# Two-layer graph network on one core: partial neighbour sums for 13 target tiles made in layer 1

### What is the reference?

```python
h = relu(layernorm(x))
ZU = einsum('nd,kdr->knr', h, U)                      # layer 1
logits = (ZU[:, src] * ZU[:, dst]).sum(-1) / 4
alpha = segment_softmax(logits, dst)
agg = segment_sum(alpha[..., None] * ZU[:, src], dst)
Z_half = 0.5 * h + 0.5 * einsum('k,knr,kdr->nd', softmax(head_w), agg, U)
residual = Z_half - (Z_half @ Dmat.T) @ Dmat
x = x + relu(Z_half + 0.5 * (residual @ Dmat) - 0.05)
h2 = relu(layernorm(x))                               # layer 2
red = segment_sum(h2[src] + relvectors[edge_type], dst)
x = x + gru_cell(red, h2, w_ih, w_hh, b_ih, b_hh)
```

### What does the change do?

In window t of layer 1, for target tiles v = t-2 from 4 to 16, TensorE multiplies blocks 0 to v of the staged count matrix with the thirds already made (three matmuls of 256 columns a block) into the free half of bank 6: five blocks ahead of the logits' transposes, the others behind them, and the dense part of the window after that. VectorE copies the sum out, it is stored to DRAM, and in layer 2 it is loaded with the rest of the count matrix and added where the first half of the sum was only copied. Layer 2 then begins at block v+1 for these tiles.

```diff
+        part_in = zs_third[0:W, 0:2 * D].rearrange("p (h d) -> p h d", h=2)
+        PARTS = range(4, 17)
+        parts_table = nc.dram_tensor("parts_table", [len(PARTS) * W, D], fp32, kind="Internal").ap()
+        part_out = sb("part_out", [W, D])
+        def rest_from(t):
+            return t + 1 if t in PARTS else 0
+        def loads_by(t):
+            return sum(64 if v in PARTS else 32 for v in range(t % 2, t + 1, 2))
@@ SyncE, prefetch
+                    if t - 3 in PARTS:
+                        store_part(t - 3)
@@ GpSimd
                 pool.wait_ge(st_counts, 32 * AHEAD)
+                pool.wait_ge(st_parts, 32 * len(PARTS))
+                pool.wait_ge(V_made, NW + CREDIT)
                 load_counts(0)
...
             def load_counts(t):
                 for lo, hi in SIXTEENTHS:
-                    pool.dma_start(many[t % 2][lo:hi, :], counts_table[t * W + lo:t * W + hi, :]).then_inc(l_counts[t % 2], 16)
+                    used = slice(rest_from(t) * W, BB)
+                    pool.dma_start(many[t % 2][lo:hi, used], counts_table[t * W + lo:t * W + hi, used]).then_inc(l_counts[t % 2], 16)
+                if t in PARTS:
+                    n = t - PARTS[0]
+                    if t >= 2:
+                        pool.wait_ge(sum_kept, 2 * (t - 1))
+                    for lo, hi in SIXTEENTHS:
+                        pool.dma_start(part_in[lo:hi, t % 2, :], parts_table[n * W + lo:n * W + hi, :]).then_inc(l_counts[t % 2], 16)
@@ VectorE, attend
                 renew(t)
+                if t - 2 in PARTS:
+                    keep_part(t - 2)
+            def keep_part(t):
+                n = t - PARTS[0]
+                dve.wait_ge(parts_summed, n + 1)
+                if n:
+                    dve.wait_ge(st_parts, 32 * n)
+                nc.vector.tensor_copy(part_out[:, :], ps(6, W, D, 2 * D)).then_inc(parts_kept, 1)
@@ VectorE, gru
-                nc.vector.tensor_copy(redS[:, :], ps(bank, W, D, 2 * D)).then_inc(sum_kept, 1)
+                if t in PARTS:
+                    dve.wait_ge(l_counts[t % 2], loads_by(t))
+                    nc.vector.tensor_tensor(redS[:, :], part_in[:, t % 2, :], ps(bank, W, D, 2 * D), ALU.add).then_inc(sum_kept, 1)
+                else:
+                    nc.vector.tensor_copy(redS[:, :], ps(bank, W, D, 2 * D)).then_inc(sum_kept, 1)
@@ ScalarE, keep_staged
+                if t - 1 in PARTS and g == 0:
+                    act.wait_ge(parts_summed, t - PARTS[0])
@@ TensorE, attend
-                dense_part(t)
+                if t - 3 in PARTS:
+                    pe.wait_ge(parts_kept, t - 2 - PARTS[0])
+                if t - 2 not in PARTS:
+                    dense_part(t)
...
                     turn_own(t - 1)
+                if t - 2 in PARTS:
+                    sum_part(t - 2, 0, 5)
                 if ahead:
                     turn_logits(t + 1)
+                if t - 2 in PARTS:
+                    sum_part(t - 2, 5, NW)
+                    dense_part(t)
...
+            def sum_part(t, lo, hi):
+                for a in range(lo, min(hi, t + 1)):
+                    if a == 0:
+                        pe.wait_ge(staged_kept, GROUPS_OF_FIVES * (t + 1))
+                        pe.wait_ge(last_third, t + 1)
+                    for m in range(3):
+                        last = mm(ps(6, W, D, 2 * D), staged[:, a * W:(a + 1) * W], thirds(a)[:, m, :],
+                                  start=a == 0 and m == 0, stop=a == t and m == 2)
+                    if a == t:
+                        last.then_inc(parts_summed, 1)
@@ TensorE, sum_blocks and gru
-                    if a == 0:
+                    if a == f:                      # f = rest_from(t)
...
-                sum_blocks(t, LEAD if t else NW - 1, NW)
+                sum_blocks(t, min(rest_from(t) + LEAD, NW) if t else NW - 1, NW)
...
-                    sum_blocks(t + 1, 0, 5)
+                    sum_blocks(t + 1, f, min(f + 5, NW))
...
-                    sum_blocks(t + 1, 5, LEAD)
+                    sum_blocks(t + 1, f + 5, min(f + LEAD, NW))
```

More of the change, by code:

```diff
@@ L113, in gnn_kernel @@
         ohT = part(W, 2 * SPAN, SPAN)
-        zs = [part(128, 3 * SPAN + h * C * KR, C * KR) for h in range(2)] + [sb("zs_third", [128, C * KR])[:, :]]
+        zs_third = sb("zs_third", [128, C * KR])
+        zs = [part(128, 3 * SPAN + h * C * KR, C * KR) for h in range(2)] + [zs_third[:, :]]
+        part_in = zs_third[0:W, 0:2 * D].rearrange("p (h d) -> p h d", h=2)
         assert 3 * SPAN + 2 * C * KR <= 2 * C * D
@@ L361, in gnn_kernel @@
         oh_made = sem("oh_made")
-        zu3_made = sem("zu3_made")
+        parts_summed = sem("parts_summed")
+        parts_kept = sem("parts_kept")
+        st_parts = sem("st_parts")
         ohk_made = sem("ohk_made")
@@ L391, in gnn_kernel @@
         h2_made = sem("h2_made")
-        red_made = sem("red_made")
         red_kept = sem("red_kept")
-        h2T_made = sem("h2T_made")
         h2T_kept = sem("h2T_kept")
@@ L402, in gnn_kernel @@
         out_made = sem("out_made")
-        any_in = zu3_made
+        any_in = parts_summed
+        red_made = parts_kept
+        h2T_made = st_parts
         any_cast = cut_raw
@@ L579, in store_counts, with store_part @@
                     sp.dma_start(counts_table[t * W + lo:t * W + hi, :], staged[lo:hi, :]).then_inc(st_counts, 16)
+            def store_part(t):
+                n = t - PARTS[0]
+                sp.wait_ge(parts_kept, n + 1)
+                for lo, hi in SIXTEENTHS:
+                    sp.dma_start(parts_table[n * W + lo:n * W + hi, :], part_out[lo:hi, :]).then_inc(st_parts, 16)
             def store_own(t):
@@ L1556, in first_of_rows @@
                     act.wait_ge(st_counts, 32 * AHEAD)
+                    act.wait_ge(parts_summed, len(PARTS))
                 nc.scalar.activation(thirds(t)[:, 0, :], flat(xs[:, :, :], t, D), ACT.Relu, bias=rsw[:, 2:3],
@@ L1931, in sum_blocks @@
                 bank = (5, 7)[t % 2]
+                f = rest_from(t)
                 for a in range(lo, hi):
-                    if a == 0:
+                    if a == f:
                         if t < AHEAD:
-                            pe.wait_ge(l_counts[t % 2], 32 * (t // 2 + 1))
+                            pe.wait_ge(l_counts[t % 2], loads_by(t))
                         else:
@@ L1945, in sum_blocks @@
                     rows = many[t % 2][:, a * W:(a + 1) * W]
-                    if a:
+                    if a != f:
                         mm(ps(bank, W, 0, D), rows, v[:, 2, :], start=False, stop=False)
-                    last = mm(ps(bank, W, 0, 2 * D), rows, v[:, 0:2, :].rearrange("p m d -> p (m d)"), start=a == 0, stop=a == NW - 1)
-                    if not a:
+                    last = mm(ps(bank, W, 0, 2 * D), rows, v[:, 0:2, :].rearrange("p m d -> p (m d)"), start=a == f, stop=a == NW - 1)
+                    if a == f:
                         mm(ps(bank, W, 0, D), rows, v[:, 2, :], start=False, stop=False)
@@ L1958, in gru @@
                 more = t + 1 < NW
-                sum_blocks(t, LEAD if t else NW - 1, NW)
+                sum_blocks(t, min(rest_from(t) + LEAD, NW) if t else NW - 1, NW)
+                f = rest_from(t + 1)
                 if more:
-                    sum_blocks(t + 1, 0, 5)
+                    sum_blocks(t + 1, f, min(f + 5, NW))
                 pe.wait_ge(sum_kept, 2 * t + 2)
```

### Where does the old version spend its time?

One profiled execution on the slowest core, in us unless ns is written; L12 is line 12 of the kernel. 1 busy time (PEld: TensorE's weight loads), 2 busy tenths in 40 slices (PEclk: granted clock), 3 DMA queues, 4 the chain that ended last, 5 costly groups with the idle time before them and its releaser, 6 DMA issues.

```text
span 1059.0 us, 14242 instructions
## 1 busy us (share of the span) xinstructions
PE 852.3 (80%) x4828; PEld 635.3 (60%) x4828; DVE 631.7 (60%) x1285; ACT 422.2 (40%) x804; POOL 648.4 (61%) x969
## 2 busy tenths in 40 slices
PE   6843787777777778778887877575999999999996
PEld 6742675555555556556665655453677677677774
DVE  5341577776787777768887765453233333388853
ACT  6423226555565555555555543341211111124441
POOL 4698888888888888888888888884001001000000
PEclk9956558777777777777777788786999999999999
DMA  9351334454445444544555444313344433421111
GB/s 197 80 154 36 73 79 120 120 121 117 120 121 130 120 116 115 124 121 117 129 128 133 117 121 105 85 52 79 98 129 125 131 123 122 133 94 49 50 50 36
DMA packets 54646, 112.99 MB, mean 107 GB/s; under 512 B 15435, under 2 KB 32968, under 8 KB 51443
## 3 DMA queue, kind: packets, MB, share of 16 engines
q1 hardware_dynamic: 34632, 81.38, 24.1%
q0 software_dynamic: 18880, 30.57, 16.8%
q10 hardware_dynamic: 1056, 0.07, 0.1%
HBM read 80.99 MB, written 30.86 MB: 106 GB/s over the span
## 4 chain that ended last, share of the span: by engine, by line
POOL 57%; PE 31%; issue 7%; DVE 2%; DMA 1%; SPq 1%; ACT 1%; POOLq 0%; DVEq 0%; ACTq 0%
POOL shared L724 28%; POOL cnt_rows L729 15%; POOL zs_third L724 13%; PE bank L1948 13%; PE bank L1947 6%; PE bank L1974 5%; PE bank L1975 2%; PE bank L1925 1%; PE bank L1875 1%; PE bank L1707 1%; PE bank L1971 1%; PE bank L1966 1%; DVE bst L885 0%; DMA xs<-in_x 0%; PE bank L1698 0%
## 5 line engine op out<-in xcount | busy, mean ns | idle before, releaser
L724 POOL DMA_INDIRECT shared<-zu_table,src_col x306 | 299.7, 980 | 51.1 <-issue 48.8
L729 POOL MEMSET cnt_rows<- 54x300 f32 x450 | 165.5, 368 | 0.3
L724 POOL DMA_INDIRECT zs_third<-zu_table,src_col x144 | 141.9, 986 | 23.0 <-issue 23.0
L999 DVE TENSOR_TENSOR setup<-iota_b,bank 128x500 bf16<-128x500 bf16 (+1 forms) x252 | 139.9, 608 | 0.8 <-PE bank L1911 0.6
L1804 PEld LDWEIGHTS bank<-zus,shared 125*128 125x128 f32 x900 | 114.0, 209 | 15.6 <-issue 15.1
L1804 PE MATMUL bank<-zus,shared 125*128 125x64 f32 x900 | 115.6, 292 | 8.0 <-ACT shared L1515 5.9
L1570 ACT ACTIVATE setup<-bank 125x500 bf16<-125x500 f32 (+1 forms) x126 | 80.8, 680 | 103.0 <-PE bank L1911 67.7
L1829 PE MATMUL bank<-layer,oh 128*125 128x84 f32 x900 | 110.1, 284 | 0.0
L1829 PEld LDWEIGHTS bank<-layer,oh 128*125 128x125 f32 x900 | 107.7, 200 | 0.1
L1911 PE MATMUL bank<-setup 128*125 128x125 bf16 x450 | 56.5, 272 | 54.6 <-DVE setup L999 47.5
L1911 PEld LDWEIGHTS bank<-setup 128*125 128x125 bf16 x450 | 46.5, 178 | 80.7 <-DVE setup L999 74.2
(11 more groups left out here) (235 smaller groups left out, 1765.8 us busy)
## 6 DMA issues: line engine op xcount, KB each, us to landing
shared<-in_edges SPq DMA_DIRECT2D x25, 1125.0 KB
counts_table<-setup SPq DMA_DIRECT2D x18, 683.6 KB
own_table<-own_out SPq DMA_DIRECT2D x25, 375.0 KB
shared<-own_table SPq DMA_DIRECT2D x25, 375.0 KB
zus<-counts_table POOLq DMA_DIRECT2D x9, 683.6 KB, 5.0
shared<-counts_table POOLq DMA_DIRECT2D x9, 683.6 KB, 4.8
shared<-zu_table,src_col POOLq DMA_INDIRECT x306
h_table<-h2s SPq DMA_DIRECT2D x25, 125.0 KB
```

The costliest lines, as they stand in the source:

```text
L724: nc.gpsimd.indirect_dma_start(out=zs[t % 3][:, j * KR:(j + 1) * KR], out_offset=None, in_=zu_table, in_offset=bass.IndirectOffsetOnAxis(a ...
L729: nc.gpsimd.memset(idle, 0.0).then_inc(idle_set, 1)
L999: nc.vector.tensor_tensor(chunk[n % 2][:, 0:(b - a) * W].rearrange("p (g w) -> p g w", w=W), io, ps(3, 128, at + a, at + b).unsqueeze(2).b ...
```

### What were the times without the change?

| | |
|---|---|
| median of three runs | 1063.13 us |
| profiled execution, its own time / its span | 1061.06 / 1059.0 us |
| TensorE busy | 852.3 us, 80% |
| VectorE busy | 631.7 us, 60% |
| ScalarE busy | 422.2 us, 40% |
| GpSimd busy | 648.4 us, 61% |
| chain that ended last | GpSimd 57%, TensorE 31%, issue 7%, VectorE 2% |
| 500 to 600 us (layer 1): TensorE busy, granted clock | 79.33 us of 100, 0.77 |
| 800 to 900 us (layer 2): TensorE busy, granted clock | 100.00 us of 100, 1.00 |

### What did the forecast say?

The prediction took gathers to bound layer 1 and TensorE to be full in layer 2. Layer 1 about 0 and 8 us gained in layer 2 (six tiles at 1.3 us) gave 1055 us, between 1043 and 1069.

### Did it help?

The edit cost 2.3% of the run time.

The changed kernel takes 1099.13 us (median of ten runs, 1080.65 to 1112.87), the kernel before 1062.06 us (ten runs beside them, 1060.87 to 1063.85). The ratio is 1.0228 (95% interval 1.0195 to 1.026). Every run of the changed kernel is slower than every run of the kernel before. The runs of the changed kernel spread, which those of before do not, and the spread goes with TensorE's mean granted clock: 0.834 in the run of 1080.65 us, 0.805 in that of 1111.36 us.

The account below looks back on a forecast made before the run.

Parts of the forecast that it names:

- layer 1: about 0: Layer 1: the 429 added matmuls, 47 us in 13 windows, were to change its time by about 0.
- the gathers as the bound of layer 1: Layer 1: GpSimd issues 18 gathers of 0.98 us a window, and VectorE waits 49.3 us for what they bring.
- one gap of 1.69 us: Layer 1: TensorE idles 1.69 us ahead of the logits' transposes, which fits the first 15 added matmuls of each window.
- The prediction's own way to the slow side: Gates' 2.7 us nearly double in seven late tiles (+10 us), layer 1 loses some 4 us: about 1069 us; slower 0.24.
- the last windows regain what was lost: Layer 1: the last six windows, without counts to make, regain the lag, as gathers run up to three windows ahead.
- The size of the matmuls: Layer 1: about 0.11 us for each added matmul at full clock, 47 us for 429, 1.6 to 5.6 us a window.
- In layer 2 the mechanism: Layer 2: VectorE's chain still needs about 10 us of a tile's 11.3, so a tile gains at most 1.3 us.
- TensorE's clock may then fall in the late tiles: Layer 2: from about target tile 10 TensorE idles 2 to 4 us a tile; a falling clock leaves seven tiles gaining nothing.

### Why was the prediction wrong?

**The main cause: in layer 1 TensorE had little time to spare, and the 429 added matmuls lengthen its windows by most of their own time.** Added alone to the kernel before, at the same places and with nothing else of the change, they cost a ratio of 1.0219 (1.0123 to 1.0316), about 24 us: 52.9 us of them, by their rows, made the thirteen windows 32 us longer. With 390 of the 429 taken out of the change, the rest of it cost 1.0035 (0.9978 to 1.0091). The change as it is costs 1.0228 (1.0195 to 1.026).

**The step that failed was "layer 1: about 0".** It rested on the gathers as the bound of layer 1, with VectorE waiting 49.3 us for their rows, and on one gap of 1.69 us in which TensorE waited for logits, said to hold the first 15 added matmuls of a window; the last six windows were to regain the rest. The prediction's own way to the slow side put the loss at some 4 us. Layer 1 ended 39.4 us later (785.46 against 746.10 us).

The gathers did run on through all of layer 1 without ever waiting for a buffer, the first at 46.5 us and the last at 723.4 us, which makes 27.1 us for the 18 of a window. But VectorE stood waiting for their rows only at the two ends: 5.5 us in the first 145 us, 44.1 us in windows 19 to 24, and nothing in between. VectorE's product in the kernel before, from 273 to 604 us (windows 6 to 18) and from 604 to 746 us (windows 19 to 24):

```profile
L1038 DVE TENSOR_TENSOR layer<-shared,bank 128x512 f32<-128x512 f32 (+1 forms) x27 | 14.7, 546 | 0.0
```

```profile
L1038 DVE TENSOR_TENSOR layer<-shared,bank 128x512 f32<-128x512 f32 (+1 forms) x9 | 5.0, 555 | 38.1 <-DMA shared<-zu_table,src_col 31.7 <-issue 4.6 <-PE bank L1804 1.7
```

The other 12.4 us of the 44.1 were for rows in the third buffer. So where the matmuls were to go, the windows ran at the pace of the loop of TensorE, VectorE and ScalarE itself: 25.5 us each (331.4 us in thirteen), 1.6 us less than the gathers need. The added matmuls take 4.4 us a window (56.7 us in thirteen). That makes an estimated 29.9 us, and 30.8 us were measured (400.3 us in thirteen). The gathers then wait 32.7 us for buffers that VectorE has not freed, and the last of them runs at 756.6 us, 33 us later.

Nor was the gap what it seemed. In one window of the kernel before, where VectorE's L1141 needs nothing but TensorE's weighted sums (L1829), the rows are:

```profile
464.29 4.11 PE L1829 MATMUL bank<-layer,oh 128*125 128x84 f32 x36
...
470.30 0.52 PE L1811 MATMUL bank<-ident,L 128*72 128x128 f32 x3 [1.69 <-DVE L L1041]
...
473.13 0.16 DVE L1141 TENSOR_SCALAR den<-bank 125x4 f32<-125x4 f32 x1 [2.88 <-remote]
```

By TensorE's row the sums end at 468.40 us; VectorE, free since 470.25 us, starts with them at 473.13 us, behind the gap and the transposes, after a wait whose releaser the profile does not know ("remote"). It waits so for 0.66 to 2.88 us in six of the thirteen windows. Read with the program's order, TensorE was still at the sums in those gaps and could not take other matmuls there; the rows show the sums too short, and the 79.33 us of 100 in which TensorE was shown busy, from 500 to 600 us, are a lower bound.

What TensorE waits for besides comes back to it. Between 500 and 600 us it waited 11.7 us for VectorE's one-hot pairs (L999), VectorE 16.9 us for ScalarE's weights (L1465), and ScalarE, which makes these behind its copy of the counts (L1570), 19.8 us for TensorE's counts (L1911):

```profile
510.95 0.91 ACT L1570 ACTIVATE setup<-bank 125x500 bf16<-125x500 f32 x2 [4.88 <-PE bank L1911]
...
512.15 1.35 DVE L1083 TENSOR_TENSOR layer<-shared,bank 128x1152 f32<-128x1152 f32 x1 [4.34 <-ACT bank L1465]
...
525.36 0.69 PE L1911 MATMUL bank<-setup 128*125 128x125 bf16 x4 [2.17 <-DVE setup L999]
```

This is a loop of hand-offs and not spare time. In a slow window after the change TensorE comes to the logits 6.4 us after they are ready (563.09 against 556.68 us), and VectorE waits 2.18 and 2.78 us for it.

**That the last windows regain what was lost was right as a mechanism, and too small.** The lag was 63.5 us at window 18 and 39.4 us at window 24: they regain 24 us. Before, VectorE waited 44.1 us for gathered rows there; after the change it waits for none, and no more is to be had, since a full window without counts still takes 19.5 to 22 us of the loop's own time. The gathers can run three windows ahead; this hides a loop that is now and then late, not one that is slower in thirteen windows on end.

**The size of the matmuls was taken too low.** 0.11 us each at full clock gave 47 us; the rows of the change show 56.7 us. In one of its windows 15 took 2.71 us (0.18 us each) at a granted clock of 0.65 and 27 took 3.11 us (0.115 us each) at 1.00.

**In layer 2 the mechanism was right, and the gain smaller than foretold: 4.5 us and not 8.** The prediction said that a tile falls from 11.3 us to the about 10 us of VectorE's chain, whatever number of blocks goes, and that TensorE's clock may then fall in the late tiles and eat the gain there: six tiles gain 1.3 us, seven nothing. Measured: 11.37 us a tile before, 10.27 us in tiles 4 to 12 after, then 13.02, 11.74, 13.25 and 13.77 us. Of TensorE's 46 us of blocks 9.9 us were gained in nine tiles, and the four behind them did not just gain nothing but lost 5.4 us. The timeline of the change at tile 13 and 15 (VectorE's add and gate sum; TensorE's transposes and gates):

```profile
937.94 0.41 DVE L1223 TENSOR_TENSOR layer<-zs_third,bank 125x256 f32<-125x256 f32 x1
...
946.42 0.69 DVE L1236 TENSOR_TENSOR layer<-bank,shared 125x512 f32<-125x512 f32 x1 [7.61 <-PE bank L2043]
...
963.63 0.68 PE L2034 MATMUL bank<-ident,layer 125*128 125x125 f32 x2 [3.89 <-DVE layer L1227]
...
964.32 0.63 PE L2015 MATMUL bank<-setup,zus 125*125 125x512 bf16 x1
...
964.96 0.63 PE L2015 MATMUL bank<-setup,zus 125*125 125x512 bf16 x1
...
966.56 2.07 PE L2042 MATMUL bank<-wihT,layer 128*125 128x512 f32 x2
...
970.66 0.38 PE L2015 MATMUL bank<-wide,shared 125*125 125x512 bf16 x1
...
970.99 0.38 PE L2015 MATMUL bank<-wide,shared 125*125 125x512 bf16 x1
```

From VectorE's add, which was a copy before, to the gate sum it is 8.48 us in tile 13 (937.94 to 946.42), where it was 6.16 us (874.68 to 880.84) in the kernel before. Two tiles on, TensorE idles 3.89 us ahead of the transposes; behind them a block takes 0.64 us (964.32 to 964.96), two passes of the gates take 2.07 us that took 1.12, and from 970.66 us a block takes 0.33 us again. Tiles 4 to 12 and 13 to 16 of the change, by stretches (us, then busy PE, PEld, DVE, ACT, POOL, granted clock, DMA share, GB/s):

```profile
856.00:938.00 82.00, 65.46 (x321) 42.42 (x320) 31.83 (x73) 11.43 (x24) 16.95 (x32) 1.00 0.38 120
938.00:990.00 52.00, 38.83 (x158) 24.12 (x159) 29.26 (x43) 9.62 (x18) 4.22 (x8) 0.77 0.24 75
```

The granted clock falls from 1.00 in tiles 4 to 12 to 0.77 in tiles 13 to 16. The Trainium skill, page "TensorE: Matmul & The Clock Gate", section "HAM oscillation — how this bites in real kernels", describes such a pattern for a kernel that waits for DMA: bursts of matmuls with waits between them, each of which starts slowly. Here the waits are for VectorE, and the trace agrees, 0.77 against 1.00. In the change with all but three of a window's added matmuls taken out, idle TensorE was given matmuls in layer 2 whose result nobody uses: the clock of the late tiles rose from 0.83 to 0.96, and layer 2 got 3 us shorter (271.7 against 274.7 us).

**What stays open.** With all but three of a window's added matmuls taken out, what is left of the change (those three, the hand-offs and the moved dense part) cost an estimated 12 us of layer 1, uncertain by about 6. With the other 390 matmuls' share of the 56.7 us (51.5 us) this makes an estimated 64 of the 69 us by which the change lengthened the thirteen windows. The bare matmuls, on a chip where the kernel before took 1115.28 us, lengthened them by 32 us only, with 52.9 us by their rows; why more of that time found room there was not found. With the dense part put back, the gap it left (13.2 us in all) and the slow target rows and sums behind it went from the rows, and the kernel was no faster (ratio 1.032, 1.0244 to 1.0396). How the 12 us divide was not tried. The spread of the change's runs goes with the granted clock, but what decides which windows run slowly was not found.

### What carries over to other kernels?

Before work is moved into a stage "because the engine idles there", look in which windows the present bound is waited for, and measure the loop of the other engines there: where it is only per cent behind, as here 25.5 us a window against 27.1, its idle time is made of hand-offs and takes little work. The test is cheap: add the bare matmuls at the intended place, with unused results, and time that before any store or load is written. And what a stage gains by giving work away is the distance to its next bound, here 1.1 us a tile of the 1.6 to 5.5 us taken away, less what a slower clock on an engine that now idles takes back.

### What did the runs show of the hardware?

TensorE's rows can end well before its results are there. In the kernel before with nothing but the bare matmuls added, TensorE and then VectorE:

```profile
571.52 1.80 PE L1893 MATMUL bank<-wide 125*125 125x256 bf16 x15
573.37 0.52 PE L1811 MATMUL bank<-ident,L 128*72 128x128 f32 x3
573.73 3.11 PE L1893 MATMUL bank<-wide 125*125 125x256 bf16 x27
...
577.08 0.68 DVE L1064 TENSOR_TENSOR_SCAN runs<-cutf,bank 72x256 f32<-72x256 f32 x1 [2.77 <-remote]
```

The transposes end at 573.89 us by the rows; the scan that waits for them starts at 577.08, 3.2 us later, after a wait of 2.77 us whose releaser the profile does not know ("remote"). What else it needs, ScalarE's cuts, was ready at 565.85 us. In the change the same step took 0.04 us in a window whose weighted sums ran at a granted clock of 0.50 (transposes to 563.58 us, scan at 563.62). So an idle stretch of TensorE in such rows is not all idle, and the 8.2 us shown for target rows and weighted sums in many windows may be a lower bound. The Trainium skill, page "Perfetto Trace Analysis", section "Tensor Engine Instruction (MATMUL, LD_WEIGHTS)", says that for TensorE the profiler works the end out from the instruction's size and does not observe it; the 3.2 us agree with that, and so do the weighted sums of the kernel before that VectorE got 4.7 us after their row's end (468.40 and 473.13 us). Why the difference is so large was not found.

Not expected either: the unchanged kernel took 1062.06, 1108.49 and 1115.28 us in three sets of runs, the last two on two different chips, with nearly all of the difference in the trace ahead of the GRU tiles (tile 0 ended at 771.82 and at 819.50 us, and the rest took 283.3 and 285.0 us).
